# A field-interaction tower: the first two steps' row windows picked by 0/1 matmuls instead of loaded from DRAM, and later tiles turned nearer to their use

### What does this kernel compute?

```python
# B, M, D = 2048, 32, 16; W0 (32, 32, 64), W1 and W2 (32, 64, 64)
e = jnp.stack([tbl_m[ids[:, m]] for m in range(32)], axis=1)      # (B, M, D), float32
x0 = xk = e
for W in (W0, W1, W2):
    xk = relu(jnp.einsum('bmd,bhd,mhk->bkd', x0, xk, W))
    outs.append(jnp.sum(xk, axis=2))
z = jnp.concatenate(outs, axis=1)                                 # (B, 192)
h = relu(jnp.concatenate([z, dense_ctx], axis=1) @ W_top1 + b_top1)
y = relu(h @ W_top2 + b_top2) @ W_top3
```

### What does the change do?

- For steps 0 and 1 the `rep_a` windows and `partner` are no longer loaded from DRAM. TensorE transposes tile 0 with its fields on the partitions (`turn_fields`), ScalarE copies that to `fields`, TensorE multiplies it by 0/1 columns of `picks` (made by VectorE from `ident`), so that each product is one window or the `partner` rows, and ScalarE copies the four windows of each step to `rep_a` (`keep_tile`). `rep_b` still comes from DRAM, its two loads first in the queue after the stores.
- Tile 1 is turned in layer 1 of step 1, tile 2 in layer 1 of step 3, and each later tile in layer 2 near the middle of an even step (`TURN_IN_SECOND`), for the step after next; before, it was turned in an odd step, three steps ahead. `turned_rows` stores the even step's rows, waits for them, and loads its `rep_a` and `partner` at once.
- GpSimd fetches a half tile one step later, and makes layer 1's products ahead of layer 2's. ScalarE shows layer 1's `x_ps` after `keep_s` and no longer before it.

```diff
-EARLY_TURN = {0: (1, 5), 2: (2, 0)}
-LATE_TURN = {s: ((s + 3) // 2, 5) for s in range(3, STEPS - 4, 2)}
+TURN_IN_FIRST = {1: (1, 2), 3: (2, 2)}
+TURN_IN_SECOND = {s: (s // 2 + 1, 4) for s in range(4, STEPS - 2, 2)}
...
+        fields = [of[0:M, :, :] for of in (x_sb[2], s_sb[2])]
+        picks = relu01[0:M, :, :].rearrange("p b d -> p (b d)")[:, 0:PICKS]
+        tile_banks = [x_ps, tr, x_ps, tr, x_ps, s_ps, x_ps, s_ps]
...                                                     (SyncE)
+            def turned_rows(i):
+
+                store_rows(2 * i)
+                sp.wait_ge(rows_stored[0], 16 * ROWS_DMAS * (i + 1))
+                for g in range(len(GROUPS)):
+                    load_a(2 * i, g)
+                load_partner(2 * i)
+                store_rows(2 * i + 1)
...
             store_rows(0)
-            sp.wait_ge(rows_stored[0], 16 * ROWS_DMAS)
-            load_a(0, 0)
-            for g, lo, hi, shift in SINGLE_BLOCKS[0:FIRST_ON_SP]:
-                sp.dma_start(partner[QUAD * g + FB * lo:QUAD * g + FB * hi, :, :].rearrange("p c n -> p (c n)"),
-                             partner_rows(0, lo, hi, shift)).then_inc(partner_in, 16)
-            load_a(0, 1)
             store_rows(1)
-            sp.wait_ge(rows_stored[1], 16 * ROWS_DMAS)
-            for g in range(len(GROUPS)):
-                load_a(1, g)
             for s in range(2):
+                sp.wait_ge(rows_stored[s], 16 * ROWS_DMAS)
                 load_b(s)
-            for s in range(STEPS - 1):
-                if s >= 3 and s + 2 < STEPS:
+            for s in range(1, STEPS - 1):
+                if s in TURN_IN_FIRST:
+                    turned_rows(TURN_IN_FIRST[s][0])
+                if s % 2 == 1 and s + 2 < STEPS:
                     load_partner(s + 2)
...
+                sp.wait_ge(slot_full, x_slots_end(2, s - 1))
+                sp.wait_ge(pool_full[2], s)
+                load_b(s + 1)
+                if s in TURN_IN_SECOND:
+                    turned_rows(TURN_IN_SECOND[s][0])
+                elif s % 2 == 1 and s + 2 < STEPS:
                     for g in range(len(GROUPS)):
...
                         load_a(s + 2, g)
-                if s in LATE_TURN:
-                    for half in range(2):
-                        store_rows(2 * LATE_TURN[s][0] + half)
...                                                     (GpSimd)
             gather(0, range(M))
-            gather(1, range(M))
+            gather(1, range(SECOND_TILE_LEAD))
             products(1, 0)
-            gather_half(4)
-            products(1, 1)
-            products(2, 0)
-            gather_half(5)
-            for s in range(1, STEPS):
-                products(2, s)
+            gather(1, range(SECOND_TILE_LEAD, M))
+            for s in range(STEPS):
                 if s + 1 < STEPS:
                     products(1, s + 1)
-                gather_half(s + 5)
+                products(2, s)
+                gather_half(s + 4)
...                                                     (TensorE)
+            def turn_fields(half, banks):
+
+                of = emb[0][:, :, :].rearrange("p m d -> p (m d)")
+                for k in range(D // 2):
+                    last = nc.tensor.transpose(banks[k // DC][0:M, P * (k % DC):P * (k % DC + 1)],
+                                               of[:, 2 * k + half:M * D:D], ident[:, :])
+                last.then_inc(fields_turned, 1)
+
+            def pick(half, at, bank):
+
+                for c in range(2):
+                    last = nc.tensor.matmul(bank[:, c, :], picks[:, at:at + P], fields[half][:, c, :],
+                                            start=True, stop=True)
+                return last
...
-            transpose(0, None)
+            pe.wait_ge(gathered[0], 16 * M)
+            turn_fields(0, [x_ps[:, c, :] for c in range(2)])
+            transpose(0, 0)
...
+            pick(0, ROWS, s_ps).then_inc(partner_shown, 1)
+            pick(0, 0, tile_banks[0]).then_inc(tile_shown, 1)
+            pe.wait_ge(x0t_ready, 1)
+            pick(0, 1, tile_banks[1]).then_inc(tile_shown, 1)
+            turn_fields(1, acc)
+            for t in range(2, A_TILES):
+                pe.wait_ge(rep_a_in[0][0], 8 * (t - 1))
+                pick(0, t, tile_banks[t]).then_inc(tile_shown, 1)
+            pe.wait_ge(fields_kept, 4)
+            pe.wait_ge(rep_a_in[0][1], 16)
+            pick(1, ROWS, tr).then_inc(partner_shown, 1)
+            pick(1, 0, tile_banks[4]).then_inc(tile_shown, 1)
             pe.wait_ge(w0_summed, 1)
             layer_of(0, 0)
+            for t in range(1, A_TILES):
+                if t >= 2:
+                    pe.wait_ge(rep_a_in[1][0], 8 * (t - 1))
+                pick(1, t, tile_banks[4 + t]).then_inc(tile_shown, 1)
             layer_of(0, 1)
...                                                     (ScalarE)
+            def keep_fields(half, banks):
+
+                act.wait_ge(fields_turned, half + 1)
+                for c, bank in enumerate(banks):
+                    nc.scalar.activation(fields[half][:, c, :], bank[0:M, :], ACT.Copy).then_inc(fields_kept, 1)
+
+            def keep_tile(t):
+
+                act.wait_ge(tile_shown, t + 1)
+                s, of = divmod(t, A_TILES)
+                nc.scalar.activation(rep_a[s][:, of, :], tile_banks[t][:, :, :].rearrange("p c n -> p (c n)"),
+                                     ACT.Copy).then_inc(rep_a_in[s][of // 2], 8)
...
+            keep_fields(0, [x_ps[:, c, :] for c in range(2)])
             take_x0t(0)
...
             square(0)
+            keep_tile(0)
+            keep_tile(1)
+            keep_fields(1, acc)
+            keep_tile(2)
+            keep_tile(3)
             square(1)
+            keep_tile(4)
             keep_x(1, 0)
+            for t in range(5, 8):
+                keep_tile(t)
             show_x(1, 0, None)
             keep_s(1, 0)
...
                 if s + 1 < STEPS:
                     keep_x(1, s + 1)
-                if s in EARLY_TURN:
-                    take_x0t(EARLY_TURN[s][0])
-                if s + 1 < STEPS:
+                    keep_s(1, s + 1)
                     show_x(1, s + 1, (2, s - 1))
-                    keep_s(1, s + 1)
+                if s in TURN_IN_SECOND:
+                    take_x0t(TURN_IN_SECOND[s][0])
                 if s < STEPS:
                     keep_relu01(1, s)
                 if s + 1 < STEPS:
                     show_s(1, s + 1, (2, s - 1))
-                if s in LATE_TURN:
-                    take_x0t(LATE_TURN[s][0])
```

More of the change, by code:

```diff
@@ L60, in turned @@
 def turned(s):
-    return 1 + sum(at < s for at in (*EARLY_TURN, *LATE_TURN))
+    return 1 + sum(at <= s for at in TURN_IN_FIRST) + sum(at < s for at in TURN_IN_SECOND)
 def row_field(r):
@@ L70 @@
                        for lo, hi, shift in ((0, g, 0), (g, P // QUAD, 1)) if lo < hi)
-SINGLE_BLOCKS = tuple((g, i, i + 1, int(i >= g)) for g in range(P // QUAD) for i in range(QUAD // FB))
-FIRST_ON_SP = 6
+PICKS = ROWS + P
+SECOND_TILE_LEAD = 22
 def partner_row(p):
@@ L132, in cin @@
         tr = ps("tr", [P, 2, CH])
-        partner_ps = [s_ps if s == 1 else tr for s in range(STEPS)]
-        partner_sb = [x_sb[2] if s == 1 else partner for s in range(STEPS)]
-        partner_total = [16 * (len(SINGLE_BLOCKS) + len(PARTNER_BLOCKS) * s) for s in range(STEPS)]
+        partner_ps = [s_ps if s == 0 else tr for s in range(STEPS)]
+        partner_total = [16 * len(PARTNER_BLOCKS) * max(0, s - 1) for s in range(STEPS)]
+        fields = [of[0:M, :, :] for of in (x_sb[2], s_sb[2])]
+        picks = relu01[0:M, :, :].rearrange("p b d -> p (b d)")[:, 0:PICKS]
+        tile_banks = [x_ps, tr, x_ps, tr, x_ps, s_ps, x_ps, s_ps]
         mlp_banks = [bank[:, c, :] for bank in (tr, x_ps, s_ps) for c in range(2)]
@@ L142, in cin @@
         ident_made = sem("ident_made")
+        picks_made = sem("picks_made")
+        fields_turned = sem("fields_turned")
+        fields_kept = sem("fields_kept")
+        tile_shown = sem("tile_shown")
         gathered = [sem(f"gathered{q}") for q in range(2)]
@@ L198, in store_rows @@
                     at = s - DRAM_STEPS
-                    sp.wait_ge(partner_in, partner_total[at])
+                    if at >= 2:
+                        sp.wait_ge(partner_in, partner_total[at])
                     for g in range(len(GROUPS)):
@@ L218, in load_a @@
                 t, n = GROUPS[g]
+                if s >= NA:
+                    sp.wait_ge(slot_full, x_slots_end(2, s - NA) + g + 1)
                 sp.dma_start(rep_a[s % NA][:, t:t + n, :], windows(s, t, n)).then_inc(rep_a_in[s % NA][g], 16)
@@ L229, in load_partner @@
                 sp.wait_ge(rows_stored[s % 2], 16 * ROWS_DMAS * (s // 2 + 1))
-                sp.wait_ge(partner_shown, 1 if s == 2 else s)
-                sp.wait_ge(squared, 1 if s == 2 else s)
+                if s > 2:
+                    sp.wait_ge(partner_shown, s)
+                    sp.wait_ge(squared, s)
```

(104 more changed lines are left out.)

### Where does the old version spend its time?

How to read it: one execution, slowest core, us unless ns; L and a number is a source line. 1 busy time by engine, 2 the same in 40 slices (tenths; PEclk the granted TensorE clock), 3 DMA queues, 4 the chain that set the end, 5 groups by cost and what they waited for, 6 DMA issues and landing times.

```text
span 1295.4 us, 13894 instructions
## 1 busy us (share of the span) xinstructions
PE 1140.9 (88%) x5008; PEld 363.1 (28%) x5008; DVE 1109.1 (86%) x505; ACT 840.0 (65%) x877; POOL 918.3 (71%) x582
## 2 busy tenths in 40 slices
PE   0029876999999999999999999999999999999998
PEld 0002221323233233323332323232332333223243
DVE  0018885999999999999999999999999999999800
ACT  0018754777777677767777777767777777677442
POOL 7746888688888788888888888887888884444200
PEclk9978987999999999999999999999999999999999
DMA  2462516444444354545454444434444545333100
GB/s 49 113 224 46 179 52 194 164 162 148 150 146 151 116 177 151 186 153 185 153 180 156 165 160 162 166 115 151 145 152 148 187 150 183 148 132 106 40 7 0
DMA packets 86254, 179.77 MB, mean 139 GB/s; under 512 B 17990, under 2 KB 64838, under 8 KB 69786
## 3 DMA queue, kind: packets, MB, share of 16 engines
q1 hardware_dynamic: 69484, 173.82, 37.3%
q0 software_dynamic: 16384, 4.23, 4.1%
q10 hardware_dynamic: 318, 0.85, 0.2%
HBM read 159.43 MB, written 19.41 MB: 138 GB/s over the span
## 4 chain that ended last, share of the span: by engine, by line
DVE 42%; issue 21%; DMA 20%; PE 9%; POOL 4%; SPq 3%; ACT 2%; ACTq 0%; DVEq 0%
DVE slot L395 40%; DMA rep_b<-rows_dram 16%; PE acc L455 4%; POOL emb L332 3%; DMA x_sb<-rows_dram 2%; SPq L206 1%; DVE z L412 1%; PE s_ps L534 1%; POOL pool_prod L353 1%; DMA rep_a<-rows_dram 1%; DVE z L405 1%; DMA rows_dram<-x0t 1%; SPq L224 1%; SPq L233 1%; PE tr L534 1%
## 5 line engine op out<-in xcount | busy, mean ns | idle before, releaser
L455 PE MATMUL acc<-slot,w_sb 128*64 128x512 f32 x3840 | 873.5, 600 | 47.1 <-DVE slot L395 46.3
L332 POOL DMA_INDIRECT emb<-in_tbl,ids_sb x512 | 485.7, 949 | 152.9 <-issue 148.9
L455 PEld LDWEIGHTS acc<-slot,w_sb 128*64 128x64 f32 x3840 | 262.4, 137 | 641.2 <-issue 440.5
L353 POOL TENSOR_TENSOR pool_prod<-s_sb,rep_b 128x4096 f32<-128x4096 f32 x32 | 286.9, 8965 | 122.7 <-PE acc L455 104.1
L395 DVE TENSOR_TENSOR slot<-x_ps,rep_b 128x2048 f32<-128x2048 f32 x128 | 286.7, 2280 | 13.6 <-issue 13.3
L395 DVE TENSOR_TENSOR slot<-x_ps,rep_a 128x2048 f32<-128x2048 f32 x128 | 286.6, 2280 | 6.3 <-ACT x_ps L608 6.3
L599 ACT ACTIVATE s_sb<-x_sb 32x1024 f32<-32x1024 f32 x256 | 270.2, 1055 | 4.1
L395 DVE TENSOR_TENSOR slot<-s_ps,rep_a 128x2048 f32<-128x2048 f32 x98 | 220.7, 2280 | 31.1 <-ACT s_ps L563 25.6
L395 DVE TENSOR_TENSOR slot<-tr,rep_a 128x2048 f32<-128x2048 f32 x62 | 139.0, 2280 | 67.5 <-ACT tr L563 60.2
L455 PE MATMUL acc<-pool_prod,w_sb 128*64 128x512 f32 x768 | 180.0, 604 | 14.1 <-POOL pool_prod L353 14.1
L587 ACT ACTIVATE x_sb<-acc 64x512 f32<-64x512 f32 x256 | 151.6, 592 | 41.8 <-PE acc L455 38.8
(11 more groups left out here) (42 smaller groups left out, 218.3 us busy)
## 6 DMA issues: line engine op xcount, KB each, us to landing
rep_a<-rows_dram SPq DMA_DIRECT2D x64, 1024.0 KB, 8.0
rep_b<-rows_dram SPq DMA_DIRECT2D x64, 1024.0 KB, 6.6
rows_dram<-x0t SPq DMA_DIRECT2D x128, 128.0 KB
emb<-in_tbl,ids_sb POOLq DMA_INDIRECT x512
partner<-rows_dram SPq DMA_DIRECT2D x60, 96.0 KB
partner<-rows_dram SPq DMA_DIRECT2D x30, 128.0 KB
partner<-rows_dram SPq DMA_DIRECT2D x60, 64.0 KB
partner<-rows_dram SPq DMA_DIRECT2D x66, 32.0 KB
```

The lines of the kernel that those rows point to most:

```text
L332: nc.gpsimd.indirect_dma_start(emb[i % 2][:, m, :], None, tables[m][:, :], bass.IndirectOffsetOnAxis(ap=ids_sb[:, i % IDS, m:m + 1], axis= ...
L353: nc.gpsimd.tensor_tensor(pool_prod[layer][:, :, :, :], s_sb[layer][:, :, :].unsqueeze(2).broadcast_to([P, 2, n, CH]), rep_tiles(s, t, n), ...
L455: last = nc.tensor.matmul(bank[H * c:H * c + H, :], weight, moving[:, c, :], start=start, stop=stop)
```

### What were the times without the change?

| | us |
|---|---|
| median of 3 runs | 1295.27 (1295.0 to 1295.48) |
| the profiled execution, its time | 1297.09 |
| its span | 1295.4 |
| VectorE busy in the span | 1109.1 (86%) |
| TensorE busy | 1140.9 (88%) |
| GpSimd busy | 918.3 (71%) |
| ScalarE busy | 840.0 (65%) |
| VectorE busy, 0 to 66 us | 0.43 |
| VectorE busy, 66 to 149 us | 48.59 |
| VectorE busy, 149 to 420 us | 250.82 |
| VectorE busy, 420 to 820 us | 400.00 |
| VectorE busy, 820 to 1220 us | 396.25 |
| VectorE busy, 1220 to 1296 us | 13.06 |
| one slot's product on VectorE | 2.28 |
| one indirect DMA on GpSimd, and the idle time behind it | 0.95 and 0.30 |
| one transposed tile, 8 transposes at 44.54 us | 1.90 |
| storing one step's rows, last issue to landing, at 50.25 us | 2.26 |
| GpSimd's products of layers 1 and 2, one each | 4.59 and 8.97 |

### Faster or slower?

Change in run time: +10.0%.

| | us |
|---|---|
| before, median of 4 | 1295.38 (1295.0 to 1295.59) |
| changed, median of 4 | 1424.84 (1423.74 to 1428.12) |
| ratio, 95% interval | 1.1004 (1.0985 to 1.1023) |
| span of the profiled execution, changed | 1426.3 |
| VectorE busy in it | 1115.7 (78%) |

The changed kernel is 10% slower. The start did come earlier. This is VectorE's timeline of the changed kernel, the lines that answer to the earlier trace rows: start, us, operation, and in brackets the idle time before it.

A forecast was written before the change was run, and what follows sets the result against it. The prediction took VectorE to bound the kernel once the steps flow. From 1295 us it took off 40 for the start and added 27 for steady-part stalls, giving 1282; it predicted 1280 us, between 1256 and 1304.

The forecast's parts named there:

- the change acts at the start and in the steady part: VectorE, busy all the time from 420 to 820 us, loses time only at both ends; the change leaves the second alone.
- the steady part gives back: Steady part: tiles turned nearer their use make VectorE stall, giving back 27 us of the gain.
- 40 us gained up to step 4: Start: on-chip picks and later turns bring step 4's first layer from 229.13 us to about 189 us.
- 25 up to layer 1: Start: on-chip transposes, copies and short matmuls bring layer 1 from 100.57 us to about 75 us, 25 us earlier.
- Turning tiles 1 and 2 later: Up to step 4: without waiting for a further half tile's fetch, its first layer comes at about 189 us.
- 2 us of stall a tile, 27 us in all: Steady part: partner rows land about when VectorE wants them, stalling it 2 us at each of 13 tiles, 27 us.
- The lead: Steady part: a tile is turned 20 us before its use, with copy, stores and loads in between.
- The strongest counter-case: Steady part: partner rows 2 us later than thought, over 4 us stall per tile, 1311 us; slower overall had chance 0.30.
- x_ps behind keep_s: Steady part, ScalarE: layer 1's x_ps is shown after keep_s of 4.25 us, where it had 2.12 us to spare.

### Why was the prediction wrong?

**The main cause.** The forecast was 1280 us, between 1256 and 1304; measured were 1424.84. The kernel became slower because a tile's rows are now stored and loaded back just before they are used, and that way takes longer than VectorE's work in between. In one stretch of the changed kernel's trace the turned tile was copied out (`x0t`) by 680.4 us, its stores had landed at 685.1 and the partner rows at 699.2, while VectorE had run out of work at 692.3. The late rows then hold up the turning of the next tile, so that two steps take some 79 us where VectorE has 68 to 70 us of work. VectorE stood still 80.7 us in 13 such waits, and 58 us more in waits for TensorE and for x_ps. With the partner rows loaded without waiting for the turned tile (the rows of an older step; the work is the same), and all else as changed, the kernel took 1308.06 us instead of 1424.84: nine tenths of the loss. With the old turns and orders put back and only the new start kept, it took 1284.06 us, 0.8% less than before.

**That the change acts at the start and in the steady part, and that the steady part gives back: right.** The end of the kernel is as it was.

**40 us gained up to step 4: wrong, 8.3 measured** (220.87 against 229.13 us). The 40 us were 25 up to layer 1 and 15 from there to step 4, and both came out small. Layer 1 was forecast for 75 us, with picks taken as short matmuls, and came at 92.66. Ten picks took 31.6 us in all, most of them 3.6 to 3.8 us each, and TensorE had hardly a pause between 44 and 92 us (46.7 of 48 us busy), so from the end of the gather on TensorE sets most of the start. From layer 1 to step 4 it was 128.2 us, against 128.6 before. Turning tiles 1 and 2 later was counted as a gain there, and VectorE waited 14.4 and 13.1 us for their rows. With the old turns that stretch took 126.1 us, so the late turns cost some 2 us where 15 were to be won.

**2 us of stall a tile, 27 us in all (13 times 2 is 26): wrong, and this is the step that failed.** The place was right: partner rows that land about when they are wanted, behind them ScalarE's queue. The size was 138 us, 10.6 for each of 13 tiles, for three reasons.

- The landing. The prediction names no time for it. The nearest row that it has is the stores' 2.26 us after their last issue; the partner rows took 8.5, behind 2 MB of rep_a and beside the next step's stores.
- The lead. The tile was to be turned 20 us before its use. It was turned 14.1 us before VectorE ran dry (678.25 to 692.34), and TensorE had waited 3.0 us for its gather, which now runs half a tile nearer to its use. The way from the transposes to the landing took 21 us (678.25 to 699.2).
- The loop. The stall was priced as one wait that ends with itself. But late partner rows hold up ScalarE's queue, so GpSimd's products come late, behind them the next gather, and so the next turn and the next partner rows. From one such copy to the next, two steps later, it was 78.9 to 80.0 us in three cases read, where two steps take VectorE 68.1 to 70.3 us. The difference, about 10 us, matches the 10.6: VectorE loses it at the partner rows (6.2) and at TensorE and x_ps after them (4.4).

The strongest counter-case that the prediction named was of this kind, the rows landing 2 us later than thought, at 1311 us. It, too, left out the loop. That the loop is cut at the partner rows is what the run of 1308.06 us shows; cutting it at the gather alone, with GpSimd's old order and the late turns, was not tried, so how much of the 138 us an earlier gather would give back stays open.

Some of what follows a stall is seen on TensorE. It waited about 3 us at each turn for the gather (41.7 us in 14 waits, none in the steady part before). In the same stretch it stood idle again for 4.69 us until the squares of the late partner rows came, and its granted clock fell. Two windows of the changed kernel (busy us of TensorE, its weight loads, VectorE, ScalarE and GpSimd; then the clock):

```profile
692.00:700.30 8.30, 4.66 (x22) 1.29 (x18) 0.34 (x1) 1.09 (x2) 6.17 (x8) 1.00 0.51 130
700.30:708.00 7.70, 6.64 (x18) 1.76 (x20) 7.67 (x4) 7.61 (x9) 5.42 (x6) 0.56 0.24 62
```

At 0.56, mostly the 1.2 GHz level, four squares took 1.97 us instead of 1.07, and VectorE then waited for TensorE to free slots. The Trainium skill, "TensorE: Matmul & The Clock Gate", part 1, says that the clock has two levels, the lower one by default, and that activity releases the upper one; these rows agree.

**x_ps behind keep_s: a small term.** The prediction let part of the stall come from ScalarE showing layer 1's result (x_ps) only after another copy of 4.25 us (keep_s). Undoing that order alone gave 1420.54 us: the waits for x_ps fell from 17 to 4 us over that stretch, and the waits for TensorE took their place.

**What stays open.** Why the partner rows need 12 to 14 us was not isolated. Loading them ahead of rep_a gave 1386.73 us, with 11.8 us from first issue to copy and rep_a then last; in 16 pieces on two queues, 1410.47 us, with all issues out 4.1 us after the stores landed instead of 5.6, and the rows about 1 us sooner, still more than 8 us after the last issue. So neither the queue's order nor the few engines of a piece explains it alone. That rep_a, the partner rows and the next step's stores, 3 MB within 14 us, share the DMA engines fits both runs, but it wasn't tried with the others taken away. The changed kernel's own trace gives an estimate: the odd steps load the same seven pieces with nothing else in that queue, and there its traffic ended 4.5 us after the last issue (705.8 to 710.3 us), not 8.5. By that, sharing is worth about 4 us of the 8.5.

### What carries over to other kernels?

A transfer chain moved nearer to its use is priced by the whole way from producer to consumer, under the traffic of that moment, and against the bottleneck engine's work in between; a landing time read from a quiet queue is the wrong row for it. Then ask whether a late arrival makes the next one late: follow the consumer's queue to the engines behind it, and if the way leads back to the same transfer, compare the time once round with the bottleneck's work. Here 79 us stood against 68 to 70, and 6.2 us of visible waiting became 10.6. And a change with a gain at the start and a new schedule for the steady part is best timed as two changes: the start alone was worth 0.8% here, and the schedule hid it behind 10%.

### What did the hardware show that was not expected?

The same pick (two products of 32 x 128 by 32 x 512 columns, four matmul records) took 1.9 to 2.0 us or 3.6 to 3.8 us in one start, in spite of nearly unbroken work on TensorE. In the run with the old turns the granted clock of 60 to 72 us was 0.50 with picks of 3.6 us. In the changed kernel's trace the clock reads 1.00 from 44 to 82 us although its picks took 3.6 to 3.8 us for most of that time, so that early part of the clock's record can't be trusted.

In the run with the old turns the trace gives each product of VectorE 2.307 us in the steady part, against 2.280 before, for the same instruction. But in the steady part a pair of products starts 4.40 us after the pair before it in both kernels, and a step takes 32.97 or 35.16 us in both, so the longer records cost no time. What sets them was not looked into.
